# Positions over the last 184 key columns in place of 192, and the bias scanned into the tile of running sums

## The chip, the cores and the metric

The kernel runs on one core of a Trainium2 chip. The metric is the device time of one execution in microseconds (us); the time shown for a kernel is the median of several executions. The engines are named as the profile names them: PE is TensorE, DVE is VectorE, ACT is ScalarE, POOL is GpSimd, SP is SyncE.

## What is computed

One transformer block on x of shape (4, 1024, 256): a modulated layer norm, attention with contextual position encoding, a gated residual, and a mixture of eight experts with a second gated residual. The part that the change touches is the position term of the attention (16 heads of 64, so 64 pairs of batch and head, 1024 query rows each):

```
G = sigmoid(sim)                                    # sim = q k^T / 8, one row of 1024 keys
P = flip(cumsum(flip(G)))                           # position of a key: sum of G from it to the row's end
P = minimum(P, 63)
E = q @ pos_emb                                     # 64 values per row
sim = sim + w * E[ceil(P)] + (1 - w) * E[floor(P)]  # w = P - floor(P)
out = softmax(sim) @ v
```

P grows from the end of a row towards its beginning and is held at 63. Once it has reached 63, every key column before that has the same term E[63]. So only the last columns of a row need their positions followed, if P reaches 63 within them.

## The kernel before

Four stages follow each other. A prologue makes the modulated, normalised input. The stage called near attention (`near_attention`) does the attention, following positions over the last WINDOW = 192 key columns only. `coverage` then looks whether any row had not reached 63 within those columns; if so, a second, general attention over all 1024 columns runs, which otherwise is skipped. `feed_forward` does the output projection, the residuals and the experts.

**Units.** The near stage works in 128 units (32 pairs of heads x 2 heads x 2 halves of the 1024 rows). A unit holds NB = 4 tiles of 128 rows side by side in a tile's free dimension, so a row of 192 followed columns becomes 768 elements; with one separator column for each tile (WP = W + 1 = 193) it is 772. Eight units are one pass of a loop written out; the first and the last eight stand outside the loop, which makes 14 passes.

**The order** is written by hand for each engine in the functions named `slot`, and units overlap: in a slot, TensorE makes the scores of unit s, VectorE and GpSimd work on positions of unit s-1 (and on the row maxima of unit s), TensorE transposes or multiplies the logits of units s-2 and s-3, ScalarE takes their exponentials. TensorE also does the projections of the next pair, one to three steps a slot; for the four q and k steps VectorE makes the low part (`dve_low`, L506).

**VectorE's work of one slot**, in its order, for unit g:
- `dve_travel` (L459): two scans over the tile C, of 386 elements each, which sum 1 - G from a row's end, held from below so that the position never passes 63. It waits until the gates are there (H_ready) and until GpSimd has read the C before.
- `dve_row_top` (L546, L547, L550) for the unit before, then `dve_covered` (L466), which keeps the largest C of the first column, and `dve_far_top` (L513).
- `dve_guard` (L483): the integer part T of C, from C rounded by ScalarE (U).
- `dve_top` (L473, L476): maxima of the scores, columns 0 to 512 and 512 to FAR = 1024 - W, four times each.
- `dve_bits` (L490) twice: masks for the six bits of T.
- `dve_move` (L500) six times, for bits 5 down to 0: the table X, in which the 64 values of E repeat along the columns, is moved by 2^bit columns where the bit is set. Afterwards X holds the table's value for each column's position. A move of bit b covers 4 x (W - 2^b) elements.
- `dve_products` (L519, L521): X times the fractions wX and vX that GpSimd made (L446, L449).
- `dve_bias` (L528): one scan over wX and vX, all 772 elements, whose result is the position term; it is written over X.
- `dve_logits` (L536) four times: zs += position term, with the row's maximum. Each writes an accumulator, and the profile shows a second short instruction for it.

Then the next slot's `dve_travel` follows. ScalarE fills X with the table before the moves (`act_table`, L399), after a wait for the logits of the unit before. `Buffers` of the near stage are in `NearBuffers`; C and X are single tiles, not doubled.

Of the kernel before, what the change touches and what calls it, by code (L numbers as in the profile page):

```python
# [9 lines left out]
ALU = mybir.AluOpType  # L10
ACT = mybir.ActivationFunctionType
# [4 lines left out]
PTS = 64  # L16
# [7 lines left out]
LOWEST = -3.0e38  # L24
MAGIC = 12582912.0
CHUNKS = N // 128
RING = 4
WINDOW = 192


def ge(eng, sem, value):

    if isinstance(value, int) and value <= 0:
        return
    eng.wait_ge(sem, value)


def apart(eng, spare):

    eng.sem_inc(spare)  # L40
# [168 lines left out]
def near_attention(nc, m, blk, hT_d, Wq, Wkv, attnT_d, sums_d, consts, ffn):  # L209

    ident, spare = consts["ident"], consts["spare"]
    NB, W, ZW, WP = 4, WINDOW, 256, WINDOW + 1
    IW = NB * 128
# [5 lines left out]
    EX = ZW - W  # L219
# [4 lines left out]
    C_ready, covered, U_ready = sem("C_ready"), sem("covered"), sem("U_ready")  # L224
    T_ready, bytes_ready, bits_ready = sem("T_ready"), sem("bytes_ready"), sem("bits_ready")
    X_set, E0_set, moved = sem("X_set"), sem("E0_set"), sem("moved")
    w_made, v_made, w_times_X, v_times_X = sem("w_made"), sem("v_made"), sem("w_times_X"), sem("v_times_X")
    bias_ready, logits_summed = sem("bias_ready"), sem("logits_summed")
# [15 lines left out]
    HALVES = [slice(0, 2 * WP), slice(2 * WP, 4 * WP)]  # L244
    padded = lambda t: t[:, :].rearrange("p (t w) -> p t w", w=WP)
    gates = [padded(t) for t in m.gates]
    C, X, wX, vX = (padded(t) for t in (m.C, m.X, m.wX, m.vX))
    zs = [t[:, :].rearrange("p (t w) -> p t w", w=ZW) for t in m.zs]
    U = m.U[:, :].bitcast(I16).rearrange("p (t w h) -> p t w h", w=WP, h=2)[:, :, :, 0]
    T, T3 = (t[:, :].rearrange("p (t w) -> p t w", w=W) for t in (m.T, m.T3))  # L250
# [3 lines left out]
    def place(s):  # L254

        return s // UP % 2, s % UP // UH, s % UH
# [137 lines left out]
    def act_table(act, g, s):  # L394

        pp, h, part = place(s)
        rows = slice(part * NB, (part + 1) * NB)
        ge(act, logits_summed, g)
        act.activation(X[:, :, 0:W].rearrange("p t (r u) -> p t r u", u=PTS),  # L399
                       m.tbl[pp][:, rows, h, :].unsqueeze(2).broadcast_to([128, NB, W // PTS, PTS]), ACT.Copy).then_inc(X_set, 1)  # L400
        act.activation(vX[:, :, W - 1], m.tbl[pp][:, rows, h, 0], ACT.Copy).then_inc(E0_set, 1)

    def act_project(act, n, pp, i):
# [48 lines left out]
    def dve_travel(dve, g, s):  # L452

        dve.wait_ge(H_ready, (NB + 1) * (g + 1))
        ge(dve, v_made, NB * g)
        ge(dve, covered, g)
        for half in (1, 0):
            cols = HALVES[half]
            dve.tensor_tensor_scan(m.C[:, cols][:, ::-1], m.gates[s % 2][:, cols][:, ::-1], m.cap[:, cols][:, ::-1], 0.0,  # L459
                                   ALU.add, ALU.max).then_inc(C_ready, 1)  # L460
# [62 lines left out]
    def dve_bias(dve, g):  # L523

        dve.wait_ge(w_times_X, g + 1)
        dve.wait_ge(v_times_X, g + 1)
        dve.wait_ge(E0_set, g + 1)
        dve.tensor_tensor_scan(m.X[:, ::-1], m.wX[:, ::-1], m.vX[:, ::-1], 0.0, ALU.add, ALU.add).then_inc(bias_ready, 1)  # L528

    def dve_logits(dve, g, s):  # L530

        dve.wait_ge(bias_ready, g + 1)
        z = zs[s % 4]
        apart(dve, spare)
        for t in range(NB):
            last = dve.tensor_tensor_reduce(z[:, t, EX:ZW], z[:, t, EX:ZW], X[:, t, 0:W], 1.0, LOWEST, ALU.add, ALU.max,  # L536
                                            m.zmax[:, t:t + 1])
        last.then_inc(logits_summed, 1)

# [87 lines left out]
    def _(act):  # L627
# [3 lines left out]
        def slot(it, s, g):  # L631
# [27 lines left out]
            if mid:  # L659
                act_table(act, *mid)  # L660
# [27 lines left out]
    def _(dve):  # L688
# [3 lines left out]
        def slot(it, s, g):  # L692
# [14 lines left out]
            if mid:  # L707
                dve_travel(dve, *mid)
# [22 lines left out]
            if mid:  # L731
                dve_products(dve, mid[0])
                dve_bias(dve, mid[0])
                dve_logits(dve, *mid)
# [28 lines left out]
class NearBuffers:  # L763


    def __init__(self, nc, ctx):
        sb = lambda n, s, d=FP32: ctx.enter_context(nc.sbuf_tensor(f"n_{n}", s, d))
        pb = lambda n, w=512: ctx.enter_context(nc.psum_tensor(f"n_{n}", [128, w], FP32))
        two = lambda n, s, d=FP32: [sb(f"{n}{i}", s, d) for i in range(2)]
        self.sem = lambda n: ctx.enter_context(nc.semaphore(n))  # L770
        W, WP = WINDOW, WINDOW + 1
        self.hTb = two("hTb", [128, KC, N])
        self.wd = two("wd", [128, KC, 3, 128])
        self.raw = two("raw", [128, 512])
        self.hi, self.lo = two("hi", [128, 512], F32R), two("lo", [128, 512], F32R)
        self.qs = [two(f"qs{p}", [128, N], F32R) for p in range(2)]
        self.ks = [[[sb(f"ks{p}{h}{i}", [128, N], F32R) for i in range(2)] for h in range(2)] for p in range(2)]
        self.va = two("va", [128, CHUNKS, 2, DH + 1])
        self.tbl = two("tbl", [128, CHUNKS, 2, PTS])
        self.steps = sb("steps", [128, 2 * PTS])  # L780
        self.identR, self.onesR = sb("identR", [128, 128], F32R), sb("onesR", [128, 128], F32R)
        self.nf, self.rb = two("nf", [128, 4, 128], F32R), sb("rb", [128, 512], F32R)
        self.cap, self.C, self.U = sb("cap", [128, 4 * WP]), sb("C", [128, 4 * WP]), sb("U", [128, 4 * WP])
        self.gates = two("gates", [128, 4 * WP])
        self.X, self.wX, self.vX = sb("X", [128, 4 * WP]), sb("wX", [128, 4 * WP]), sb("vX", [128, 4 * WP])
        self.T, self.T3 = sb("T", [128, 4 * W]), sb("T3", [128, 4 * W], I32)
        self.high_bits, self.low_bits = sb("high_bits", [128, 4 * W], I32), sb("low_bits", [128, 4 * W], I32)
        self.zs = [sb(f"zs{i}", [128, N]) for i in range(4)]
        self.fmax, self.top, self.zmax = two("fmax", [128, 8]), sb("top", [128, 4]), sb("zmax", [128, 4])
        self.pr = [sb(f"pr{i}", [128, 512]) for i in range(RING)]  # L790
        self.oraw = two("oraw", [DH + 1, 512])
        self.pS, self.pT = [pb(f"pS{i}", N) for i in range(2)], [pb(f"pT{i}") for i in range(2)]
        self.pO, self.pM = pb("pO"), pb("pM")
# [33 lines left out]
def near_fill(nc, m, pos_emb, consts):  # L827

    W, WP = WINDOW, WINDOW + 1
    with ExitStack() as ctx:  # L830
# [702 lines left out]
def coverage(nc, m, consts, flag):  # L1533

    with ExitStack() as ctx:
# [6 lines left out]
        @block.vector  # L1542
        def _(dve):
            dve.tensor_scalar(missed[:, :], most[:, :], WINDOW - 1 - CAP + 0.5, None, ALU.is_gt).then_inc(compared, 1)
            dve.wait_ge(compared, 1)
            dve.reduce_max(m.zmax[:, 0:1], missed[:, :], AX).then_inc(compared, 1)
            dve.wait_ge(counted, 1)
            dve.tensor_copy(flag[0:1, 0:1], ps[0:1, 0:1]).then_inc(flagged, 1)
            dve.wait_ge(flagged, 1)
# [474 lines left out]
```

## Time and profile before

| | us |
|---|---|
| median of 3 runs | 3231.22 |
| lowest, highest | 3230.34, 3232.67 |
| the profiled execution | 3236.45 |
| its span, first to last instruction | 3234.8 |

Busy shares over the whole span: PE 93%, DVE 87%, ACT 55%, POOL 22%. The near stage takes from about 90 us to about 2780 us. The feed-forward stage follows to the end. The granted TensorE clock is 1.00 of full speed over the middle of the near stage and 0.98 over the whole span.

In the groups a line says: line, engine, operation, written tile <- read tiles, shapes, count | busy us, mean ns of one | idle time of the engine just before them, and what ended it. A tile of the near stage has the prefix n_. In a timeline a row has start and duration in us; two rows of one engine can overlap, since an instruction can start while the one before finishes.

### The profile page before, as it was taken

What the parts mean: (1) busy time and instruction counts of PE and PEld (TensorE: products, weight loads), DVE (VectorE), ACT (ScalarE), POOL (GpSimd) and SP (SyncE); (2) the same over time, 40 slices, a digit from 0 to 9 for tenths busy, and PEclk for the clock granted to TensorE, in tenths of its full rate; (3) what the DMA queues carried; (4) which work ended last, traced back from release to release, by engine and by line L of the source; (5) the groups of instructions that cost most, each with busy time, mean ns of one, the idle gap of its engine ahead of it and who ended that gap; (6) DMA issues with size and microseconds to landing.
All of it is one profiled execution on the core that took longest, in us unless ns stands there. A gap on an engine that the chain in (4) does not pass through costs nothing. (4 is left out here: it accounts for less than half of the span.)

```text
span 3234.8 us, 49442 instructions
## 1 busy us (share of the span) xinstructions
PE 3019.9 (93%) x11698; PEld 1818.2 (56%) x11698; DVE 2829.6 (87%) x5565; ACT 1787.4 (55%) x3734; POOL 704.1 (22%) x1160
## 2 busy tenths in 40 slices
PE   4599999999999999999999999999999999599998
PEld 3355555555556555555555555555555555255554
DVE  5499999999999999999999999999999999366666
ACT  1366656666666565656666656565666665233332
POOL 0022212222222122222222222122222222133333
PEclk8799999999999999999999999999999999799999
DMA  3422222222222222222222222222222210144452
GB/s 124 126 69 64 64 64 64 64 64 64 64 64 64 64 64 64 64 64 63 50 62 62 64 64 64 64 64 64 64 64 62 62 41 16 42 107 105 109 108 61
DMA packets 187265, 221.69 MB, mean 69 GB/s; under 512 B 21144, under 2 KB 123680, under 8 KB 182432
## 3 DMA queue, kind: packets, MB, share of 16 engines
q1 hardware_dynamic: 185504, 215.49, 26.5%
q0 software_dynamic: 1536, 4.20, 0.3%
q14 instruction: 205, 1.68, 0.2%
q8 instruction: 20, 0.33, 0.0%
HBM read 93.25 MB, written 25.69 MB: 37 GB/s over the span
## 5 line engine op out<-in xcount | busy, mean ns | idle before, releaser
L361 PE MATMUL n_pO<-n_pr,n_va 128*65 128x512 f32 x2048 | 1060.0, 599 | 75.3 <-ACT n_pr L431 50.2
L431 ACT ACTIVATE n_pr<-n_pT 128x512 f32<-128x512 f32 x1024 | 595.8, 596 | 449.5 <-PE n_pT L347 291.1
L343 PE MATMUL n_pT<-n_qs,n_ks 128*128 128x512 f32 x1536 | 776.9, 587 | 0.0
L446 POOL TENSOR_TENSOR n_wX<-n_T,n_C 128x192 f32<-128x192 f32 x512 | 290.8, 568 | 1886.8 <-DVE n_T L483 1461.5
L324 PE MATMUL n_pS<-n_ks,n_qs 128*128 128x512 f32 x2048 | 595.1, 413 | 26.7 <-DVE n_fmax L476 15.3
L343 PEld LDWEIGHTS n_pT<-n_qs,n_ks 128*128 128x128 f32 x1536 | 288.8, 190 | 391.3 <-issue 382.2
L500 DVE COPY_PREDICATED n_X<-n_low_bits,n_X 128x752 f32<-128x752 uint8 (+2 forms) x384 | 435.9, 1135 | 18.7
L361 PEld LDWEIGHTS n_pO<-n_pr,n_va 128*65 128x65 f32 x2048 | 255.8, 136 | 323.7 <-issue 118.4
L324 PEld LDWEIGHTS n_pS<-n_ks,n_qs 128*128 128x128 f32 x2048 | 361.5, 190 | 119.8 <-issue 61.1
L500 DVE COPY_PREDICATED n_X<-n_high_bits,n_X 128x640 f32<-128x640 uint8 (+2 forms) x384 | 390.4, 1017 | 0.9 <-ACT n_X L399 0.6
L473 DVE TENSOR_REDUCE n_fmax<-n_pS 128x1 f32<-128x512 f32 x512 | 346.3, 676 | 14.7 <-PE n_pS L324 14.7
L449 POOL TENSOR_TENSOR n_vX<-n_C,n_T 128x191 f32<-128x191 f32 x512 | 289.8, 566 | 239.2 <-DVE n_X L500 239.2
L386 ACT ACTIVATE n_U<-n_C 128x386 f32<-128x386 f32 x256 | 134.8, 527 | 301.0 <-DVE n_C L459 301.0
L347 PE MATMUL n_pT<-n_rb,n_onesR 128*128 128x512 f32 x768 | 300.9, 392 | 0.0
L299 PE MATMUL n_pM<-n_hTb,n_wd 128*128 128x512 f32 x512 | 246.2, 604 | 20.2 <-DMA n_wd<-in_L_attn_Wkv_dram 17.2
L459 DVE TENSOR_TENSOR_SCAN n_C<-n_gates,n_cap 128x386 f32<-128x386 f32 x256 | 231.8, 947 | 34.3 <-issue 34.1
L476 DVE TENSOR_REDUCE n_fmax<-n_pS 128x1 f32<-128x320 f32 x512 | 243.6, 476 | 0.0
L372 ACT ACTIVATE n_gates<-n_pS 128x192 f32<-128x192 f32 x512 | 169.9, 332 | 126.9 <-PE n_pS L324 125.8
L528 DVE TENSOR_TENSOR_SCAN n_X<-n_wX,n_vX 128x772 f32<-128x772 f32 x128 | 226.2, 1767 | 11.5
L1734 PE MATMUL pE<-w_ew,h2T 128*128 128x512 f32 x512 | 232.9, 598 | 0.0
L350 PE MATMUL n_pT<-n_rb,n_onesR 128*128 128x512 f32 x256 | 205.3, 802 | 0.0
L374 ACT ACTIVATE n_zs<-n_pS 128x256 f32<-128x256 f32 x512 | 196.0, 383 | 0.0
(135 smaller groups left out, 3845.7 us busy)
## 6 DMA issues: line engine op xcount, KB each, us to landing
n_hTb<-hT_scratch SPq DMA_DIRECT2D x32, 1024.0 KB, 4.9
n_ks<-n_hi SPq DMA_DIRECT2D x256, 128.0 KB, 2.4
n_ks<-n_lo SPq DMA_DIRECT2D x256, 128.0 KB, 2.4
n_qs<-n_hi SPq DMA_DIRECT2D x128, 128.0 KB, 2.3
n_qs<-n_lo SPq DMA_DIRECT2D x128, 128.0 KB, 2.4
attnT_scratch<-n_oraw SPq DMA_DIRECT2D x128, 128.0 KB
aT<-attnT_scratch SPq DMA_DIRECT2D x32, 512.0 KB, 4.6
rc<-recip_scratch SPq DMA_DIRECT2D x64, 256.0 KB, 8.6
```

The source lines that it names most:

```text
L299: last = pe.matmul(m.pM[:, :], w[:, k, "qk".index(what), :], x[:, k, half * 512:half * 512 + 512], start=(k == 0), stop=(k == KC - 1))
L324: last = pe.matmul(m.pS[(s * NB + t) % 2][:, half * 512:half * 512 + 512], m.qs[pp][h][:, part * IW + t * 128:part * IW + (t + 1) * 128], ...
L343: pe.matmul(bank[:, 0:IW], ks[:, c * 128:(c + 1) * 128], m.qs[pp][h][:, part * IW:(part + 1) * IW], start=(j == 0), stop=False)
L347: last = pe.matmul(bank[:, 0:IW], m.onesR[:, :], m.rb[:, :], start=False, stop=True)
L361: pe.matmul(m.pO[0:DH + 1, 0:IW], m.va[pp][:, c, h, :], m.pr[c % RING][:, 0:IW], start=(c == 0), stop=(c == CHUNKS - 1)).then_inc(pv_done, 1)
L431: act.activation(m.pr[c % RING][:, 0:IW], m.pT[c % 2][:, 0:IW], ACT.Exp).then_inc(exp_done, 1)
L446: gp.tensor_tensor(wX[:, t, 0:W], T[:, t, :], C[:, t, 0:W], ALU.subtract).then_inc(w_made, 1)
L449: gp.tensor_tensor(vX[:, t, 0:W - 1], C[:, t, 1:W], T[:, t, 0:W - 1], ALU.subtract).then_inc(v_made, 1)
L473: dve.reduce_max(m.fmax[s % 2][:, t:t + 1], sl[:, 0:512], AX)
L476: dve.reduce_max(m.fmax[s % 2][:, NB + t:NB + t + 1], sl[:, 512:FAR], AX).then_inc(S_max, 1)
L500: dve.copy_predicated(X[:, :, 0:W - sh], masks[bit][:, :, 0:W - sh], X[:, :, sh:W]).then_inc(moved, 1)
L1734: last = pe.matmul(pE[q][:, :], h[:, k, :], ew[:, k, 2 * q:2 * q + 2, :].rearrange("p e n -> p (e n)"), start=(k == 0), stop=(k == KC - 1))
```

## The change

WINDOW becomes 184, and with it every width derived from it: W = 184, WP = 185, FAR = 840. The separator columns, caps and the limit in `coverage` follow by the same formulas. Three things go with it:
- The table tile X needs whole repeats of 64 columns. It keeps 3 repeats (TURNS = 3, 192 columns a tile), all filled by ScalarE as before, and the kernel works on the last 184 columns of each.
- The scan of the position term now writes C, the tile of the running sums, whose content is no longer needed then, and the logits read C in place of X. The moves and products still use X.
- Two waits of VectorE on VectorE are added. The travel scans of a unit wait for the logits of the unit before (`logits_summed`), which read C now. The scan of the position term waits for `dve_covered` of its own unit, which read C's first column.

The order of the instructions on every engine is the same as before.

```diff
@@ -25,7 +25,8 @@
-WINDOW = 192
+WINDOW = 184
+TURNS = -(-WINDOW // PTS)
@@ -244,7 +245,9 @@
-    C, X, wX, vX = (padded(t) for t in (m.C, m.X, m.wX, m.vX))
+    C, wX, vX = (padded(t) for t in (m.C, m.wX, m.vX))
+    turns = m.X[:, :].rearrange("p (t w) -> p t w", w=TURNS * PTS)
+    X = turns[:, :, TURNS * PTS - W:TURNS * PTS]
@@ -396,8 +399,8 @@
-        act.activation(X[:, :, 0:W].rearrange("p t (r u) -> p t r u", u=PTS),
-                       m.tbl[pp][:, rows, h, :].unsqueeze(2).broadcast_to([128, NB, W // PTS, PTS]), ACT.Copy).then_inc(X_set, 1)
+        act.activation(turns.rearrange("p t (r u) -> p t r u", u=PTS),
+                       m.tbl[pp][:, rows, h, :].unsqueeze(2).broadcast_to([128, NB, TURNS, PTS]), ACT.Copy).then_inc(X_set, 1)
@@ -453,6 +456,7 @@
         dve.wait_ge(H_ready, (NB + 1) * (g + 1))
         ge(dve, v_made, NB * g)
+        ge(dve, logits_summed, g)
         ge(dve, covered, g)
@@ -525,7 +529,8 @@
         dve.wait_ge(E0_set, g + 1)
-        dve.tensor_tensor_scan(m.X[:, ::-1], m.wX[:, ::-1], m.vX[:, ::-1], 0.0, ALU.add, ALU.add).then_inc(bias_ready, 1)
+        dve.wait_ge(covered, g + 1)
+        dve.tensor_tensor_scan(m.C[:, ::-1], m.wX[:, ::-1], m.vX[:, ::-1], 0.0, ALU.add, ALU.add).then_inc(bias_ready, 1)
@@ -533,7 +538,7 @@
-            last = dve.tensor_tensor_reduce(z[:, t, EX:ZW], z[:, t, EX:ZW], X[:, t, 0:W], 1.0, LOWEST, ALU.add, ALU.max,
+            last = dve.tensor_tensor_reduce(z[:, t, EX:ZW], z[:, t, EX:ZW], C[:, t, 0:W], 1.0, LOWEST, ALU.add, ALU.max,
                                             m.zmax[:, t:t + 1])
@@ -782,7 +787,7 @@
-        self.X, self.wX, self.vX = sb("X", [128, 4 * WP]), sb("wX", [128, 4 * WP]), sb("vX", [128, 4 * WP])
+        self.X, self.wX, self.vX = sb("X", [128, 4 * TURNS * PTS]), sb("wX", [128, 4 * WP]), sb("vX", [128, 4 * WP])
```

## Rows read from the trace of the kernel before

**Rows 1.** The page: the span, and section 1, busy time of each engine.
```profile
span 3234.8 us, 49442 instructions
...
PE 3019.9 (93%) x11698; PEld 1818.2 (56%) x11698; DVE 2829.6 (87%) x5565; ACT 1787.4 (55%) x3734; POOL 704.1 (22%) x1160
```

**Rows 2.** Windows: length, then busy time (instructions) per engine, granted clock, DMA share, GB/s.
```profile
1000.00:2000.00 1000.00, 972.39 (x3865) 585.71 (x3864) 951.35 (x1743) 617.22 (x1308) 211.86 (x388) 1.00 0.24 62
```

**Rows 3.** Waits of VectorE, 150 to 2700 us: total us, times, longest.
```profile
DVE n_C L459 <- issue: 34.1, 13, 2.8
```

**Rows 4.** Timeline of VectorE: start, duration in us; three units' first scans, two extra subtractions.
```profile
1601.13 1.81 DVE L459 TENSOR_TENSOR_SCAN n_C<-n_gates,n_cap 128x386 f32<-128x386 f32 x2 [2.62 <-issue]
...
1620.87 1.81 DVE L459 TENSOR_TENSOR_SCAN n_C<-n_gates,n_cap 128x386 f32<-128x386 f32 x2
...
1661.37 1.81 DVE L459 TENSOR_TENSOR_SCAN n_C<-n_gates,n_cap 128x386 f32<-128x386 f32 x2
...
1666.78 0.82 DVE L506 TENSOR_TENSOR n_lo<-n_raw,n_hi 128x512 fp32r<-128x512 f32 x1
...
1668.47 0.68 DVE L506 TENSOR_TENSOR n_lo<-n_raw,n_hi 128x512 fp32r<-128x512 f32 x1
...
1682.24 1.81 DVE L459 TENSOR_TENSOR_SCAN n_C<-n_gates,n_cap 128x386 f32<-128x386 f32 x2
```

**Rows 5.** Groups of VectorE, shapes apart: count, busy us, mean ns, idle before.
```profile
L473 DVE TENSOR_REDUCE n_fmax<-n_pS 128x1 f32<-128x512 f32 x512 | 346.3, 676 | 14.7 <-PE n_pS L324 14.7
L476 DVE TENSOR_REDUCE n_fmax<-n_pS 128x1 f32<-128x320 f32 x512 | 243.6, 476 | 0.0
L459 DVE TENSOR_TENSOR_SCAN n_C<-n_gates,n_cap 128x386 f32<-128x386 f32 x256 | 231.8, 947 | 34.3 <-issue 34.1 <-ACT n_gates L379 0.2
L528 DVE TENSOR_TENSOR_SCAN n_X<-n_wX,n_vX 128x772 f32<-128x772 f32 x128 | 226.2, 1767 | 11.5
L500 DVE COPY_PREDICATED n_X<-n_low_bits,n_X 128x760 f32<-128x760 uint8 x128 | 164.1, 1282 | 0.1
L536 DVE CUSTOM_DVE_ANT_0 n_zs<-n_zs,n_X 128x192 f32<-128x192 f32 x512 | 153.2, 355 | 29.3 <-DVE n_X L528 29.3
...
L500 DVE COPY_PREDICATED n_X<-n_high_bits,n_X 128x704 f32<-128x704 uint8 x128 | 123.8, 967 | 0.1
L519 DVE SCALAR_TENSOR_TENSOR n_wX<-n_wX,n_X 128x768 f32<-128x768 f32 x128 | 122.7, 958 | 4.4
...
L500 DVE COPY_PREDICATED n_X<-n_high_bits,n_X 128x640 f32<-128x640 uint8 x128 | 114.9, 898 | 0.6 <-ACT n_X L399 0.6
...
L490 DVE TENSOR_SCALAR n_low_bits<-n_T 128x768 int32<-128x768 int32 x128 | 70.3, 549 | 0.0
...
L871 DVE TENSOR_SCALAR n_cap<-n_T 128x193 f32<-128x193 int32 x4 | 1.0, 261 | 0.1
```

**Rows 6.** Timeline of VectorE, the end of the unit before 1661.37.
```profile
1657.26 0.95 DVE L521 SCALAR_TENSOR_TENSOR n_vX<-n_vX,n_X 128x764 f32<-128x764 f32 x1
1658.30 1.77 DVE L528 TENSOR_TENSOR_SCAN n_X<-n_wX,n_vX 128x772 f32<-128x772 f32 x1
1660.25 0.36 DVE L536 CUSTOM_DVE_ANT_0 n_zs<-n_zs,n_X 128x192 f32<-128x192 f32 x1 [0.19 <-DVE n_X L528]
...
1661.10 0.35 DVE L536 CUSTOM_DVE_ANT_0 n_zs<-n_zs,n_X 128x192 f32<-128x192 f32 x1
1661.37 0.08 DVE L536 DVE_READ_ACCUMULATOR2_ANT n_zmax<- 128x1 f32 x1
```

**Rows 7.** Timeline of VectorE in the feed-forward stage, a wait behind an accumulator read.
```profile
3091.16 0.08 DVE L1852 DVE_READ_ACCUMULATOR sel<-prg 128x1 f32 x1
3091.27 0.16 DVE L1853 SCALAR_TENSOR_TENSOR ws<-ws 128x1 f32<-128x1 f32 x1
```

**Rows 8.** Groups of TensorE, 1601.1 to 1765.6 us, the one with the idle time.
```profile
L361 PE MATMUL n_pO<-n_pr,n_va 128*65 128x512 f32 x128 | 66.2, 598 | 4.6 <-ACT n_pr L431 2.8 <-ACT n_oraw L437 1.6
```

**Rows 9.** Timeline of VectorE, the longest of these gaps that was looked at.
```profile
1597.30 0.36 DVE L536 CUSTOM_DVE_ANT_0 n_zs<-n_zs,n_X 128x192 f32<-128x192 f32 x1 [0.54 <-DVE n_X L528]
```

## The prediction

> **What bounds the kernel now.** I read the page's busy shares first: PE is busy for 93% of the span and DVE for 87% [rows 1]. Both are candidates. In the middle of the near stage the windows give 972 and 951 us of 1000, ScalarE 617 and GpSimd 212 [rows 2]. A share cannot decide between the first two, so I looked at who waits. Of the 2550 us looked at in the near stage, VectorE spends 34.1 us in front of the travel scans on "issue", in 13 places of at most 2.8 us [rows 3]: that is the turn of the loop, at the first scan of a pass. On other engines it hardly waits at all; its larger groups show idle times of 0.0 to 14.7 us in total, or on VectorE itself [rows 5]. TensorE, on the other hand, shows idle time behind ScalarE in each pass [rows 8].
>
> The better evidence is the length of a unit on VectorE. From the first scan of one unit to that of the next: 1620.87 - 1601.13 = 19.74 us in a unit without a low-part subtraction (L506), and 1682.24 - 1661.37 = 20.87 us in one with two [rows 4]. The difference is 1.13 us, about what two subtractions add to VectorE's list: 0.82 + 0.68 = 1.50 us, less some overlap at their ends [rows 4]. TensorE has two projection steps in each of these two units (v in the first, k in the second). The unit's length follows VectorE's list, without holes. So **VectorE is the bound** of the near stage, with TensorE close behind, and what is taken off a unit of VectorE comes off 128 times, until TensorE's room is used up.
>
> **Shorter instructions.** For every operation the cost has a fixed part and a slope, and only the slope shrinks. I take slopes between two sizes of one operation where rows have them [rows 5].
> - Scans: (1767 - 947) / (772 - 386) = 2.12 ns an element. A unit loses 2 x 16 in the travel scans and 32 in the bias scan, 64 elements: 136 ns.
> - Moves: (967 - 898) / (704 - 640) = 1.08 ns. Each of six loses 4 x 8 = 32 elements, together 192: 207 ns. The move of 760 elements takes 1282 ns, some 250 above this slope; what makes it long does not scale with size as far as the rows tell, and I leave it in place.
> - Guard and the two products: no second size of this operation. The reductions give (676 - 476) / (512 - 320) = 1.04 ns an element. 3 x 32 x 1.04 = 100 ns.
> - Masks: (549 - 261) / (768 - 193) = 0.50 ns. 2 x 32 x 0.50 = 32 ns.
> - Logits: at 1.04 ns, 4 x 8 x 1.04 = 33 ns.
> - Against this, the second score maximum grows from 320 to 328 columns, since it takes the columns that are no longer followed: 4 x 8 x 1.04 = 33 ns more.
>
> Sum: 136 + 207 + 100 + 32 + 33 - 33 = 475 ns a unit, x 128 = **60.8 us**. If the times shrank in proportion to size instead (mean of the three move rows 1.49 ns an element, scans 2.45 and 2.29, guard and products 1.25, masks 0.71, logits 1.85), it would be 286 + 152 + 120 + 46 + 59 - 33 = 630 ns or 81 us; a bound, since fixed parts are plain in the rows. The lower bound, with the moves at 1.04 and the mask slope at half, is 450 ns or 58 us. ScalarE (gates, rounding, bytes) and GpSimd (fractions) shorten too, by 4%, beside VectorE and worth nothing: both have room [rows 2]. The table fill stays at 768 elements. TensorE's work is unchanged.
>
> **The added wait before the travel scans.** Today the first scan starts at 1661.37, at the same time as the accumulator read of the last logits instruction, which ends at 1661.45 [rows 4, 6]: the instructions overlap. With the wait for logits_summed the scan starts only when that read has finished and its signal has come round. Three rows price it. In the feed-forward stage an instruction waits for exactly such a read: it ends at 3091.24 and the next starts at 3091.27, 0.03 us later [rows 7]. Behind L521, L528 waits for it and then passes one more wait that is long satisfied (E0_set): 11.5 us over 128, 0.09 us each [rows 5, 6]. Behind the scan L528 the logits start 29.3 / 128 = 0.23 us later [rows 5]. So the cost is the lost overlap 0.08 plus 0.03 to 0.23: between 0.11 and 0.31 us. The new wait has the form of L528's (a blocking one, then a satisfied `covered`), so I take 0.08 + 0.09 = 0.17 us. It counts in 128 - 13 = 115 units, because at the loop's turn the 2.6 us of issue [rows 3] cover it: 115 x 0.17 = **19.6 us lost** (12.7 to 35.7). Queued behind the waiting scan are all of VectorE's work and, through C, ScalarE's rounding, which VectorE wants back for its guard instruction; nothing overtakes, so the delay is felt in full and once.
>
> **The wait for covered before the bias scan** is satisfied long before: its signal comes from L466, which runs right behind the travel scans, at the start of the unit. It only adds one more wait to pass after the blocking one. One such in L528's gap against none in rows 7 makes 0.09 - 0.03 = 0.06 us; the gap before L519, which also has one behind the blocking wait, is only 4.4 / 128 = 0.03 us [rows 5]. Bounds 0 and 0.06, I take 0.03: 128 x 0.03 = **3.8 us lost** (0 to 7.7).
>
> **Other places.** The scan writes C and not X: same size, same engine, no cost by any row. X comes free earlier, but its refill still waits for the same signal and is not late now (0.6 us in total before the first move [rows 5]). X's rows are 192 apart and not 193, which I cost at nothing. The limit in `coverage`: on the reference's inputs I summed the gates of all 65,536 rows over their last 184 columns; the smallest sum is 69.1 (71.4 over 192), against 63, so no row is missed and the general attention stays skipped.
>
> **A rule against the row.** The Trainium skill, page "VectorE: DVE Perf Modes", section "The DRAIN you can't avoid", says that between chained Vector instructions the pipeline empties in any case, so that a semaphore between them costs nothing extra. Here rows 6 and 4 show overlap without a wait and rows 5 and 7 gaps with one; they speak against it. By the rule the new waits would be free and the gain the whole 60.8 us; it is the first rival below.
>
> **The sum.** The profiled execution is 3236.45 us, 1.65 over its span and 5.2 over the median; the stretches are the same. 60.8 - 19.6 - 3.8 = 37.4 us. 3236.45 - 37.4 = 3199.0, and from the median 3231.2 - 37.4 = **3194 us**, the number that I give.
>
> **The rivals.**
> - The waits are free (8%). The instructions merely overlap in the record and the pace is set by something that a wait does not touch. Against it: the gaps of rows 5 to 7. For it: 0.03 us in rows 7 is small. Gain 58 to 61 us, 3231.2 - 60.8 = 3170.
> - TensorE takes over (12%). In one pass of eight units it shows 4.6 us of idle time, of which 1.6 hang on its own chain over the output copy (n_oraw) and 2.8 on ScalarE [rows 8]. If only this 2.8 us and 0.2 of rest can be taken up, the cap is 3.0 x 16 = 48 us, above the forecast's 37. But its ends are modelled and part of that idle time belongs to the loop's turn; with half reachable the cap is 24 us, giving 3207. For it: 972 us busy in 1000. It decides once VectorE saves more than about 0.19 us a unit.
> - The moves do not get shorter (8%), because what makes some of them long (1282 ns for 760 elements) is not their size, or the table's new row distance costs as much. Without the 207 ns the saving is 268 x 128 = 34.3, less 23.4 = 11 us: 3220.
> - Slower (5%): the signal behind the last logits instruction takes long. The gap behind L528 was 0.54 us in a single unit [rows 9], its mean 0.23. At 0.08 + 0.54 in all 115 units the wait costs 71 us, with the second wait at 7.7 it is 79 against 61 saved: +18, 3249. It turns the sign from 0.47 us a unit on.
> - The general attention runs (1%): at least another near stage, 128 x 20.3 = 2600 us more (20.3 is the middle of the two units [rows 4]), so over 5830.
>
> **Chances and range.** The forecast has 66%, with its bounds: gain at least 58 - 35.7 - 7.7 = 15, giving 3217, and at most 81 - 12.7 = 68, giving 3163, which proportional shrinking alone reaches. Taking in the free waits and TensorE's cap and leaving the last tail outside, the range is 3170 to 3218 and leaves out the slower case, the general path and most of the case of the moves. About 0.2%, or 6.5 us, is what can be told from no change: faster means under 3224.8. That holds for the forecast, the first two rivals and most of the third: 0.89. Same: 0.05, slower: 0.06.
>
> **What would show it.** Right: units of about 19.4 us without subtraction (19.74 - 0.475 + 0.17 + 0.03) and 20.6 with two; scans of 913 and 1699 ns; a gap of about 0.1 us before the first travel scan, where rows 6 have none. Wrong: VectorE with idle time before L473 on PE's scores (TensorE's cap), moves as long as before (third rival), a gap over 0.4 us before the travel scan (slower), or no gap at all with the unit at 19.27 us (free waits).

## The result, and the profile after

| | before | changed |
|---|---|---|
| median, us | 3231.94 (4 runs) | 3187.12 (4 runs) |
| lowest, highest | 3230.34, 3233.36 | 3186.19, 3189.58 |
| the profiled execution | 3236.45 | 3187.12 |
| its span | 3234.8 | 3185.4 |

The ratio is 0.9863, with a 95% interval of 0.9846 to 0.9880: 44.8 us less, where 37.4 less (3194 us) was forecast. The general attention did not run.

The page of the changed kernel, the span and the engines' busy times (compare [rows 1]):

```profile
span 3185.4 us, 49683 instructions
...
PE 2997.8 (94%) x11698; PEld 1822.5 (57%) x11698; DVE 2752.7 (86%) x5565; ACT 1776.9 (56%) x3734; POOL 686.2 (22%) x1160
```

VectorE's busy time fell by 76.9 us, the span by 49.4. So the instructions shrank by more than the time did, and something was added between them. The groups of VectorE, shapes apart, are those of [rows 5]; the columns are count, busy us, mean ns, idle time before and what ended it:

```profile
L477 DVE TENSOR_REDUCE n_fmax<-n_pS 128x1 f32<-128x512 f32 x512 | 348.0, 680 | 20.2 <-PE n_pS L327 19.9
L480 DVE TENSOR_REDUCE n_fmax<-n_pS 128x1 f32<-128x328 f32 x512 | 248.5, 485 | 0.0
L463 DVE TENSOR_TENSOR_SCAN n_C<-n_gates,n_cap 128x370 f32<-128x370 f32 x256 | 223.9, 916 | 60.6 <-issue 32.7 <-DVE n_zmax L541 19.0 <-ACT n_gates L375 8.6
L533 DVE TENSOR_TENSOR_SCAN n_C<-n_wX,n_vX 128x740 f32<-128x740 f32 x128 | 217.7, 1700 | 11.4
L504 DVE COPY_PREDICATED n_X<-n_low_bits,n_X 128x728 f32<-128x728 uint8 x128 | 154.8, 1210 | 0.1
L541 DVE CUSTOM_DVE_ANT_0 n_zs<-n_zs,n_C 128x184 f32<-128x184 f32 x512 | 149.0, 347 | 24.7 <-DVE n_C L533 24.7
L504 DVE COPY_PREDICATED n_X<-n_high_bits,n_X 128x704 f32<-128x704 uint8 x128 | 142.7, 1115 | 0.1
...
L523 DVE SCALAR_TENSOR_TENSOR n_wX<-n_wX,n_X 128x736 f32<-128x736 f32 x128 | 118.5, 926 | 4.4
...
L504 DVE COPY_PREDICATED n_X<-n_high_bits,n_X 128x672 f32<-128x672 uint8 x128 | 117.2, 916 | 0.1
...
L504 DVE COPY_PREDICATED n_X<-n_high_bits,n_X 128x608 f32<-128x608 uint8 x128 | 107.8, 842 | 4.2 <-DVE n_low_bits L494 3.0 <-ACT n_X L402 1.0
L510 DVE TENSOR_TENSOR n_lo<-n_raw,n_hi 128x512 fp32r<-128x512 f32 x128 | 93.4, 730 | 27.2 <-ACT n_hi L414 27.2
...
L494 DVE TENSOR_SCALAR n_low_bits<-n_T 128x736 int32<-128x736 int32 x128 | 68.3, 534 | 0.0
...
L517 DVE TENSOR_TENSOR n_top<-n_fmax 128x4 f32<-128x4 f32 x128 | 20.9, 164 | 6.4 <-issue 5.2
```

Three things are to be seen. The scans fell from 947 and 1767 to 916 and 1700 ns, near the slope. The moves fell by much more than theirs: 1282 to 1210, 967 to 916, 898 to 842. And the travel scans have 60.6 us of idle time in front of them where they had 34.3, most of the difference put down to VectorE's own n_zmax, the accumulator of the logits. The 8.6 us put down to ScalarE's gates are the same gap under another name: of the 115 travel scans outside the loop's turn 100 start 0.20 us after the last accumulator read ends, and in one that names L375 (the scan at 1632.39, shown further down) the unit's own gates had been finished at 1623.09; L375 there writes the next unit's. One such place in the timeline, the counterpart of [rows 6]:

```profile
1591.76 0.35 DVE L541 CUSTOM_DVE_ANT_0 n_zs<-n_zs,n_C 128x184 f32<-128x184 f32 x1
1592.03 0.08 DVE L541 DVE_READ_ACCUMULATOR2_ANT n_zmax<- 128x1 f32 x1
1592.32 1.75 DVE L463 TENSOR_TENSOR_SCAN n_C<-n_gates,n_cap 128x370 f32<-128x370 f32 x2 [0.20 <-DVE n_zmax L541]
```

The accumulator read starts at 1592.03, the scan at 1592.32. In [rows 4, 6] both start at 1661.37.

### The profile page after: what moved, and what is told of

Its sections match the earlier page's. It is cut to its first block and busy times, and to the rows that moved or that the text cites. A ratio compares the mean times of both kernels' runs of the same rounds, so it can differ in the third digit from the quotient of the medians.

```text
span 3185.4 us, 49683 instructions
## 1 busy us (share of the span) xinstructions
PE 2997.8 (94%) x11698; PEld 1822.5 (57%) x11698; DVE 2752.7 (86%) x5565; ACT 1776.9 (56%) x3734; POOL 686.2 (22%) x1160
## 5 line engine op out<-in xcount | busy, mean ns | idle before, releaser
L449 POOL TENSOR_TENSOR n_wX<-n_T,n_C 128x184 f32<-128x184 f32 x512 | 282.0, 551 | 1857.8 <-DVE n_T L487 1444.2
L504 DVE COPY_PREDICATED n_X<-n_low_bits,n_X 128x720 f32<-128x720 uint8 (+2 forms) x384 | 411.7, 1072 | 18.7
L504 DVE COPY_PREDICATED n_X<-n_high_bits,n_X 128x608 f32<-128x608 uint8 (+2 forms) x384 | 367.8, 958 | 4.4 <-DVE n_low_bits L494 3.0
L477 DVE TENSOR_REDUCE n_fmax<-n_pS 128x1 f32<-128x512 f32 x512 | 348.0, 680 | 20.2 <-PE n_pS L327 19.9
L452 POOL TENSOR_TENSOR n_vX<-n_C,n_T 128x183 f32<-128x183 f32 x512 | 279.9, 547 | 237.8 <-DVE n_X L504 237.8
L463 DVE TENSOR_TENSOR_SCAN n_C<-n_gates,n_cap 128x370 f32<-128x370 f32 x256 | 223.9, 916 | 60.6 <-issue 32.7
L389 ACT ACTIVATE n_U<-n_C 128x370 f32<-128x370 f32 x256 | 131.1, 513 | 232.2 <-DVE n_C L463 232.2
L375 ACT ACTIVATE n_gates<-n_pS 128x184 f32<-128x184 f32 x512 | 166.3, 325 | 154.3 <-PE n_pS L327 153.9
L480 DVE TENSOR_REDUCE n_fmax<-n_pS 128x1 f32<-128x328 f32 x512 | 248.5, 485 | 0.0
L533 DVE TENSOR_TENSOR_SCAN n_C<-n_wX,n_vX 128x740 f32<-128x740 f32 x128 | 217.7, 1700 | 11.4
```

What stands on the lines that cost most here:

```text
L449: gp.tensor_tensor(wX[:, t, 0:W], T[:, t, :], C[:, t, 0:W], ALU.subtract).then_inc(w_made, 1)
L452: gp.tensor_tensor(vX[:, t, 0:W - 1], C[:, t, 1:W], T[:, t, 0:W - 1], ALU.subtract).then_inc(v_made, 1)
L477: dve.reduce_max(m.fmax[s % 2][:, t:t + 1], sl[:, 0:512], AX)
L480: dve.reduce_max(m.fmax[s % 2][:, NB + t:NB + t + 1], sl[:, 512:FAR], AX).then_inc(S_max, 1)
L504: dve.copy_predicated(X[:, :, 0:W - sh], masks[bit][:, :, 0:W - sh], X[:, :, sh:W]).then_inc(moved, 1)
```

## The experiments

Seven kernels ran. Theory A of the expectations is that the added wait for the logits costs about 0.3 us in each unit (the stall); rival B is that waits are free; theory C and rival D are about why some moves are long. The times in the table are medians.

| kernel | us | against before (3233.3) |
|---|---|---|
| scan into C, window 192 | 3257.66 | 1.0077 (1.0061 to 1.0094) |
| window 184, scan into X | 3168.48 | 0.9795 (0.9779 to 0.9812) |
| window 184, two tiles C | 3162.33 | 0.9778 (0.9761 to 0.9794) |
| before, GpSimd at once | 3315.11 | 1.0249 (1.0232 to 1.0266) |
| changed, one maximum first | 3228.69 | 0.9982 (0.9972 to 0.9991) |
| window 176, two tiles C | 3138.15 | 0.9707 (0.9690 to 0.9723) |
| two tiles C, next maximum before the logits | 3292.28 | 1.0182 (1.0165 to 1.0199) |

### The scan into C alone

```diff
-WINDOW = 184
+WINDOW = 192
```
(against the changed kernel)

> The changed kernel with WINDOW back at 192: only the scan into C, X's rows 192 apart, and the two added waits are left of the change. Theory A (the wait for the logits costs a stall of about 0.24 us plus 0.08 us of lost overlap in 115 units, the extra wait before the bias scan next to nothing): 37 us slower than before, 3265 to 3272, the time split into 0.2 to 0.3 us gaps before the travel scans. My sum on record would give 23 us, 3255. Rival B (waits cost nothing, the pipeline empties anyway): 3230 to 3235. On the moves: if X's new row distance made them shorter than forecast in the changed kernel (20 to 39 ns each beyond the slope), they are shorter than before here too, 6 moves by about 160 ns a unit, and the whole is only some 17 us slower, 3248; if size or GpSimd did it, they keep their 898, 967, 1185, 1074, 1282 and 1050 ns.

Measured: 3257.66 us against 3233.34 of before, 24.3 us slower. The half of the change that concerns the tile is a loss by itself; the window brings all of the gain. The groups:

```profile
L463 DVE TENSOR_TENSOR_SCAN n_C<-n_gates,n_cap 128x386 f32<-128x386 f32 x256 | 232.3, 949 | 60.5 <-issue 32.5 <-DVE n_zmax L541 27.4 <-ACT n_gates L382 0.2
...
L504 DVE COPY_PREDICATED n_X<-n_low_bits,n_X 128x760 f32<-128x760 uint8 x128 | 164.1, 1282 | 0.1
L541 DVE CUSTOM_DVE_ANT_0 n_zs<-n_zs,n_C 128x192 f32<-128x192 f32 x512 | 153.2, 355 | 24.6 <-DVE n_C L533 24.6
L504 DVE COPY_PREDICATED n_X<-n_high_bits,n_X 128x736 f32<-128x736 uint8 x128 | 149.8, 1170 | 0.1
...
L504 DVE COPY_PREDICATED n_X<-n_high_bits,n_X 128x704 f32<-128x704 uint8 x128 | 122.0, 953 | 0.1
...
L504 DVE COPY_PREDICATED n_X<-n_high_bits,n_X 128x640 f32<-128x640 uint8 x128 | 112.3, 878 | 0.0
```

Idle time before the travel scans is 60.5 us in place of 34.3, so 26.2, and with the lost overlap of 115 x 0.08 = 9.2 the wait costs 35 us. That is near theory A's 37, but the whole missed its 3265 to 3272 and came out near the 3255 of the recorded sum, because three things give back. The agreement with the sum is luck: its price of the wait was too low by as much as these three give. The moves sum to 6399 ns a unit in place of 6456 (878 for 898, 953 for 967, 1170 for 1185, 760 elements unchanged at 1282): 57 ns x 128 = 7.3 us, with X's rows 192 apart in place of 193. If row distance is the cause, it gave a third of the 160 ns a unit that was expected of it. And the idle time before the logits fell from 29.3 to 24.6 and that before L555 from 18.7 to 13.4, 10 us together, while L517 got 5 more with the releaser "issue". Two stalls of about 0.4 us in each pass of the loop have changed their place: some of the 26 us before the travel scans are these. They are seen in the changed kernel, a gap of 0.57 us and one of 0.37 where other units have 0.20 and none:

```profile
1572.63 1.75 DVE L463 TENSOR_TENSOR_SCAN n_C<-n_gates,n_cap 128x370 f32<-128x370 f32 x2 [2.42 <-issue]
...
1575.33 0.16 DVE L517 TENSOR_TENSOR n_top<-n_fmax 128x4 f32<-128x4 f32 x1 [0.37 <-issue]
...
1612.53 1.75 DVE L463 TENSOR_TENSOR_SCAN n_C<-n_gates,n_cap 128x370 f32<-128x370 f32 x2 [0.57 <-DVE n_zmax L541]
...
1632.39 1.75 DVE L463 TENSOR_TENSOR_SCAN n_C<-n_gates,n_cap 128x370 f32<-128x370 f32 x2 [0.20 <-ACT n_gates L375]
...
1652.81 1.75 DVE L463 TENSOR_TENSOR_SCAN n_C<-n_gates,n_cap 128x370 f32<-128x370 f32 x2 [0.20 <-ACT n_gates L375]
```

They come once a pass at a fixed place, as the 2.4 us of "issue" do, so I take them for the supply of instructions and not for the semaphore. That is argued from their regularity, not shown by a run. 26.2 + 9.2 - 7.3 - 4.7 - 5.3 + 5.0 = 23.1 us, against 19.3 in the spans of the two profiled executions (3254.1 - 3234.8) and 24.3 in the medians.

### The window alone

```diff
-WINDOW = 192
+WINDOW = 184
...
-        act.activation(X[:, :, 0:W].rearrange("p t (r u) -> p t r u", u=PTS),
+        first = W % PTS
+        act.activation(X[:, :, 0:first], m.tbl[pp][:, rows, h, PTS - first:PTS], ACT.Copy).then_inc(X_set, 1)
+        act.activation(X[:, :, first:W].rearrange("p t (r u) -> p t r u", u=PTS),
...
-            dve.wait_ge(X_set, g + 1)
+            dve.wait_ge(X_set, 2 * g + 2)
```
(against the kernel before)

> The window at 184 alone: the scan writes X as before, no added waits; ScalarE fills the table in two pieces (4 x 56 and 4 x 128 elements), since X's rows are 185 apart. Theory A: without the stall of 0.32 us a unit it is 37 us faster than the changed kernel, 3146 to 3155. Rival (TensorE's room is used up, cap of 24 to 48 us of gain over before): 3183 to 3207, and VectorE shows idle time on scores before its maxima. Rival B (waits free): 3187 like the changed kernel. Moves: with row distance as the cause of their shortness they are 20 to 39 ns longer than the changed kernel's 842, 916, 1115, 1014, 1210, 993 ns; with size or GpSimd as the cause, equal within 10 ns.

Measured: 3168.48 us, 64.9 less than before and 19 less than the changed kernel. Theory A's 3146 to 3155 was missed by 13 us. Its groups:

```profile
L461 DVE TENSOR_TENSOR_SCAN n_C<-n_gates,n_cap 128x370 f32<-128x370 f32 x256 | 223.2, 913 | 35.0 <-issue 34.8 <-ACT n_gates L379 0.2
L530 DVE TENSOR_TENSOR_SCAN n_X<-n_wX,n_vX 128x740 f32<-128x740 f32 x128 | 217.6, 1700 | 11.5
L502 DVE COPY_PREDICATED n_X<-n_low_bits,n_X 128x728 f32<-128x728 uint8 x128 | 156.2, 1220 | 0.1
L538 DVE CUSTOM_DVE_ANT_0 n_zs<-n_zs,n_X 128x184 f32<-128x184 f32 x512 | 148.9, 347 | 29.3 <-DVE n_X L530 29.3
L502 DVE COPY_PREDICATED n_X<-n_high_bits,n_X 128x704 f32<-128x704 uint8 x128 | 145.1, 1134 | 0.1
...
L502 DVE COPY_PREDICATED n_X<-n_high_bits,n_X 128x608 f32<-128x608 uint8 x128 | 110.5, 863 | 7.1 <-ACT n_X L401 6.9 <-DVE n_low_bits L492 0.2
L508 DVE TENSOR_TENSOR n_lo<-n_raw,n_hi 128x512 fp32r<-128x512 f32 x128 | 93.5, 730 | 27.2 <-ACT n_hi L413 27.2
```

The stall is gone (35.0 us before the travel scans, 34.8 of them the loop's turn). The moves took 863, 932, 1134, 1022, 1220 and 1009 ns, 6180 together, where the changed kernel has 842, 916, 1115, 1014, 1210 and 993, 6090: with X's rows 185 apart each is 8 to 21 ns longer than with 192, so the row distance seems to be worth 90 ns a unit or 11.5 us here. The expectation held in its sign, but only one of the six moves reached the 20 to 39 ns of it. Row distance was not changed alone: ScalarE also fills the table in two pieces here. The stall is not what shortens them, since the kernel with two tiles C, which has none, keeps rows 192 apart and takes 6089 ns. The run also shows that 276 of the 366 ns by which the moves shrank in the changed kernel come with the window alone, more than the slope's 207. The bias scan's idle time is 11.5 us here and 11.4 in the changed kernel: **the added wait for covered costs nothing**.

Why only 19 of the stall's 35 us were won: the idle time before the travel scans is 25.6 us less and the overlap gives 9.2, but the moves take 11.5 back, the idle time before the first move 2.9, the gap before the logits 4.6 and the one before L552 5.3, while L515 waits 5.0 less and the maxima 1.2. That makes 16.7, against 16.6 us between the spans (3185.4 and 3168.8).

### Two tiles C, no wait for the logits

```diff
-    C, wX, vX = (padded(t) for t in (m.C, m.wX, m.vX))
+    Cs, (wX, vX) = [padded(t) for t in m.C], (padded(t) for t in (m.wX, m.vX))
...
-        ge(dve, logits_summed, g)
         ge(dve, covered, g)
...
-        dve.tensor_tensor_scan(m.C[:, ::-1], m.wX[:, ::-1], m.vX[:, ::-1], 0.0, ALU.add, ALU.add).then_inc(bias_ready, 1)
+        dve.tensor_tensor_scan(m.C[s % 2][:, ::-1], m.wX[:, ::-1], m.vX[:, ::-1], 0.0, ALU.add, ALU.add).then_inc(bias_ready, 1)
```
(against the changed kernel; all other uses of C take the tile of the unit's parity)

> The changed kernel with two tiles C, used by turns, so that the travel scans need not wait for the logits of the unit before; the wait for covered before the bias scan stays. Theory A: the travel scan again starts with the last accumulator read, its idle time falls from 60.6 to about 34 us, and the kernel gains 27 + 9 = 36 us over the changed one, 3150 to 3157. My recorded price (19.6 us): 3168. Rival TensorE: as TensorE has only some 15 us of idle time behind ScalarE left, VectorE's gain turns into waits before L477 and the kernel stays above 3170. Rival B: 3187.

Measured: 3162.33 us, 24.8 less than the changed kernel's 3187.12 (the kernel before stood 1.4 higher in this comparison). The travel scans' idle time:

```profile
L477 DVE TENSOR_REDUCE n_fmax<-n_pS 128x1 f32<-128x512 f32 x512 | 347.4, 678 | 21.1 <-PE n_pS L327 21.0
...
L463 DVE TENSOR_TENSOR_SCAN n_C<-n_gates,n_cap 128x370 f32<-128x370 f32 x256 | 223.2, 914 | 33.3 <-issue 33.1 <-ACT n_gates L382 0.2
```

33.3 us, all but 0.2 the loop's turn: 27.3 us less, and the overlap of 9.2 us is back. Of these 36 some 25 reached the end (23 in the spans): more than the recorded price of 19.6 us, which gave 3168, and less than theory A's, whose 3150 to 3157 was missed by 5 us. VectorE's idle time fell by 16.6 us in all, so 10.7 of the 27.3 came up in other places. Hardly any of that is TensorE's (21.1 us before the maxima against 20.2); VectorE waits 7.8 us for ScalarE's table before the first move where it waited 1.0, 4.3 for the bytes where it waited 1.1, and "issue" shows 5.3 us before L470 in place of the 5.2 before L517. I read this as ScalarE's steps coming due earlier than it can make them; no run took that apart.

### GpSimd's fractions in one stretch

```diff
-        if t >= 2:
-            gp.wait_ge(moved, 6 * g + 2 * t - 3)
         gp.tensor_tensor(wX[:, t, 0:W], T[:, t, :], C[:, t, 0:W], ALU.subtract).then_inc(w_made, 1)
-        if t >= 2:
-            gp.wait_ge(moved, 6 * g + 2 * t - 2)
```
(against the kernel before)

> The kernel before with one change: GpSimd no longer waits for the moves between its fractions, so all eight of a unit run in one stretch after T, beside the maxima, masks and the first move, and none beside the moves of bits 3 to 0. Theory C (a GpSimd instruction beside a VectorE instruction that reads two tiles lengthens it): the moves of 736 and 760 elements fall from 1185 and 1282 to about 1000 and 1030 ns, and what now runs beside GpSimd (masks, L506, first move of 640) gets longer by as much or less; the time within 10 us of before. Rival D (the length of these moves is their own, by shift or mask byte): 1185 and 1282 stay within 15 ns.

Measured: 3315.11 us, 82 slower, where no more than 10 was expected. Three groups of the kernel before that [rows 5] does not show:

```profile
L500 DVE COPY_PREDICATED n_X<-n_high_bits,n_X 128x736 f32<-128x736 uint8 x128 | 151.7, 1185 | 0.1
...
L506 DVE TENSOR_TENSOR n_lo<-n_raw,n_hi 128x512 fp32r<-128x512 f32 x128 | 101.5, 793 | 28.4 <-ACT n_hi L411 28.4
L490 DVE TENSOR_SCALAR n_high_bits<-n_T 128x768 int32<-128x768 int32 x128 | 76.3, 596 | 1.1 <-ACT n_T L392 0.9
```

The groups of this run:

```profile
L469 DVE TENSOR_REDUCE n_fmax<-n_pS 128x1 f32<-128x512 f32 x512 | 346.7, 677 | 13.8 <-PE n_pS L324 13.8
...
L496 DVE COPY_PREDICATED n_X<-n_high_bits,n_X 128x640 f32<-128x640 uint8 x128 | 164.3, 1284 | 0.0
...
L496 DVE COPY_PREDICATED n_X<-n_low_bits,n_X 128x760 f32<-128x760 uint8 x128 | 131.9, 1031 | 0.1
...
L496 DVE COPY_PREDICATED n_X<-n_high_bits,n_X 128x736 f32<-128x736 uint8 x128 | 127.9, 999 | 0.1
...
L502 DVE TENSOR_TENSOR n_lo<-n_raw,n_hi 128x512 fp32r<-128x512 f32 x128 | 113.7, 888 | 28.6 <-ACT n_hi L411 28.6
L486 DVE TENSOR_SCALAR n_low_bits<-n_T 128x768 int32<-128x768 int32 x128 | 112.2, 877 | 0.0
```

Theory C's mechanism is right, within 1 ns of the lengths it gave: moves with no GpSimd work beside them take 999 (736 elements) and 1031 ns (760), down from 1185 and 1282. So the odd lengths of [rows 5] are not the shift's. But what now runs beside GpSimd pays more: the mask instructions go from 549 to 877 and 596 to 838 ns, the first move from 898 to 1284, the second from 967 to 1057, L506 (L502 here) from 793 to 888. Moves together 6426 in place of 6456, masks + 570, the subtraction + 95: 635 ns a unit, 81 us, which is the whole loss. The maxima, which read PSUM, do not notice (677 for 676 ns). That is what the waits of GpSimd for single moves are for: they put its third and fourth pair of fractions under the maxima. The Trainium skill, page "SBUF — State Buffer", section "SBUF: two separate sides", has VectorE and GpSimd share one pair of ports that one of them holds for a whole instruction; the same page, section "Who interferes with whom", says of a `tensor_reduce` that it never contends. The rows agree that the reduction keeps its time and that moves, masks and L506 pay beside GpSimd, with 386 ns on one move as the largest price; whether one engine is shut out for a whole instruction they do not show.

### One maximum between the logits and the travel scans

```diff
             before = unit(it, s, g, 2)
+            top(0)
             if mid:
                 dve_travel(dve, *mid)
...
-            top(0)
             top(1)
```
(against the changed kernel)

> The changed kernel with one VectorE step moved: the first row maximum of the next unit (0.68 and 0.49 us, scores in PSUM, no use of C) stands between the logits and the travel scans in place of behind the guard. The wait for the logits is still there, but its signal has 1.1 us to come round. Theory A (the gap of 0.20 us and the lost overlap of 0.08 us are the latency of VectorE's own signal): the gap before the travel scans goes, 25 us faster than the changed kernel, about 3162, if TensorE's scores are there in time. Rival (the wait costs by its mere presence, as one more thing to pass): stays at 3187. Second rival (the scores of the next unit are not ready then): the gap turns into one before the maximum, 3187 or above.

Measured: 3228.69 us, 41.6 slower than the changed kernel, where theory A had it 25 us faster. The groups:

```profile
L463 DVE TENSOR_TENSOR_SCAN n_C<-n_gates,n_cap 128x370 f32<-128x370 f32 x256 | 222.6, 912 | 0.2 <-DVE n_zmax L541 0.2
...
L504 DVE COPY_PREDICATED n_X<-n_high_bits,n_X 128x608 f32<-128x608 uint8 x128 | 117.0, 914 | 0.0
L494 DVE TENSOR_SCALAR n_low_bits<-n_T 128x736 int32<-128x736 int32 x128 | 108.0, 843 | 0.0
```

A stretch of the same kernel's timeline, VectorE, from the last accumulator read to the travel scans (start, duration in us):

```profile
1636.64 0.08 DVE L541 DVE_READ_ACCUMULATOR2_ANT n_zmax<- 128x1 f32 x1
1636.64 0.69 DVE L477 TENSOR_REDUCE n_fmax<-n_pS 128x1 f32<-128x512 f32 x1
1637.24 0.49 DVE L480 TENSOR_REDUCE n_fmax<-n_pS 128x1 f32<-128x328 f32 x1
1637.65 1.74 DVE L463 TENSOR_TENSOR_SCAN n_C<-n_gates,n_cap 128x370 f32<-128x370 f32 x2
```

Theory A held for the wait: its idle time is 0.2 us in all, and the scan starts 0.08 us before the maximum ahead of it ends. So a wait whose signal has had 1.1 us to come costs nothing; the price is the time until the signal is there, and not the presence of the wait. The kernel lost all the same, by what the previous experiment shows: with one maximum fewer behind the guard instruction, the masks (534 to 843 ns) and part of the first moves (842 to 914) slid beside GpSimd's first fractions. 309 ns for the second mask, 247 for the first (558 to 805), 72 for the first move and 54 for L510 (730 to 784) are 0.68 us a unit, 87 us. The stall that was saved gives back some 35, which leaves 52 where 41.6 was lost. Counted by the engine, VectorE was busy for 72.1 us more (2824.8 against 2752.7, overlaps counted once) and idle for 29.5 less, together the 42.6 us between the spans; how the other 10 us are shared out among overlaps and gaps was not followed.

### The same eight columns once more

```diff
-WINDOW = 184
+WINDOW = 176
```
(against two tiles C)

> Two tiles C and WINDOW = 176 (the smallest sum of gates over the last 176 columns is 65.9 on these inputs, so the general attention stays skipped): the same eight columns taken off once more, from a kernel without the stall. If VectorE is still the bound: the same 0.475 us by slopes plus some 0.08 us of less time beside GpSimd in 128 units, 60 to 70 us off 3162, 3092 to 3102. If TensorE takes over (it is busy for 986 of 1000 us with two tiles C at 184): at most its idle time, 14 us in 1000, so 25 to 38 us off, 3125 to 3137, with VectorE idle before its row maxima on scores and before the first move on ScalarE's table.

Measured: 3138.15 us, 24.2 less than with 184 columns, and the fastest kernel here; it is 1 us outside the 3125 to 3137 that was expected if TensorE takes over. The stretch of 1000 us in the middle of the near stage (columns as in [rows 2]):

```profile
1000.00:2000.00 1000.00, 989.92 (x4003) 611.14 (x4001) 931.00 (x1813) 632.86 (x1355) 205.10 (x400) 1.00 0.25 65
```

The waits of VectorE, 150 to 2700 us: total us, times, longest:

```profile
DVE n_fmax L477 <- PE n_pS L327: 38.5, 66, 0.9
```

The instructions shrank as before (scans 882 and 1633 ns, the move of bit 1 1155), but VectorE now stands 38.5 us in 66 places before its maxima, waiting for TensorE's scores; it was 7.2 us in 19 places with 184 columns. TensorE is busy for 990 of 1000 us. This is the mechanism of the prediction's second rival, TensorE's cap, one step beyond the change. The limit in `coverage` holds here by a smaller margin: the smallest sum is 65.9 against 63 on these inputs, and other inputs would run the general attention sooner.

### The next unit's maximum before the logits

```diff
                 dve_bias(dve, *mid)
+            if not isinstance(it, int) or it * UB + s + 1 < G:
+                dve_top(dve, g + 1, (s + 1) % UB, 0)
+            if mid:
                 dve_logits(dve, *mid)
```
(against two tiles C; the first maximum is taken from its old place)

> Two tiles C at 184, and the first row maximum of the next unit moved in between the scan of the position term and the logits that wait for it. It covers the 0.19 us of idle time and 0.08 us of lost overlap there. VectorE's list becomes 0.27 us a unit shorter: 30 us off 3162, 3132, if the scores of the next unit are there by then. They are ready only about when the scan of the position term ends (before: scores done about 1639.0 us, scan ended 1639.8 us), so the rival is that VectorE waits for TensorE there and for as long as it gained: 3155 to 3175, idle time before the maxima up from 21 to over 50 us.

Measured: 3292.28 us, 130 slower than with two tiles C, far outside both expectations. The waits of VectorE, same columns:

```profile
DVE n_fmax L477 <- PE n_pS L327: 88.5, 89, 1.5
```

Two groups over the whole run:

```profile
L477 DVE TENSOR_REDUCE n_fmax<-n_pS 128x1 f32<-128x512 f32 x512 | 348.4, 680 | 106.1 <-PE n_pS L327 105.8
...
L494 DVE TENSOR_SCALAR n_low_bits<-n_T 128x736 int32<-128x736 int32 x128 | 108.0, 843 | 0.0
```

The rival's mechanism is there, 88.5 us in 89 places on scores that are not made yet (up to 1.5 us). The gap before the logits did go (24.3 to 0.6 us), but the masks and the first move are as long as in the experiment with one maximum first (843 and 918 ns), again some 0.68 us a unit or 87 us. 87 + 85 more of waiting for scores (105.8 against 21.0) - 24 - 10 of overlap = 138, against 130 measured. The first fault is that the maximum is asked for before its scores are made, the second that it is missing in the place where it covered GpSimd.

## Why the prediction was right

The mechanism was right: VectorE bounds the near stage, a narrower window shortens its list, and the added wait for the logits takes a part back. The sum came within 7.4 us and inside the range, and that it came so near is in part luck: two of its terms were mis-sized, in opposite directions. With the gain alone as it measured, the forecast would have been 20 us off, and with the wait alone 23.

- **VectorE is the bound**: right. The time went with VectorE's list in all kernels up to 184 columns without a moved maximum, and TensorE's share rose from 972 of 1000 us [rows 2] to 982 in the changed kernel, 986 with two tiles C and 990 with 176 columns, where it began to hold the pace.
- **Scans, guard, products, logits**: right. The three scans fell by 31 + 31 + 67 = 129 ns (forecast 136), guard and products by 97 (100), the logits by 32 (33). The maxima grew by 9 for the added columns, as said, and by 4 for the others, 52 ns a unit and not 33.
- **Moves**: the step that was too small. 366 ns a unit in place of 207. The slope from 640 to 704 elements was sound for 736 and 760: it gives 1002 and 1027 ns, and with no GpSimd beside them they took 999 and 1031; what I "left in place", the 250 ns on top of the move of 760, is time beside GpSimd's instructions, and it shrank too. I put that down to less time beside them, which no run took apart: GpSimd's fractions became 17 to 19 ns shorter (568 to 551, 566 to 547) and the second maxima that cover them 9 ns longer. That made 276 with the window alone. The other 90 ns go with X's row distance of 192, which I had costed at nothing with no row for it; no run changed the distance alone. Why 192 should be better than 193 or 185 no run tells.
- **Masks and L506**: the masks fell by 53 and not 32 ns, and L506, which I had not counted, by 63 at unchanged size (793 to 730). Both stand in the stretch in which GpSimd works. I take it for the same cause, which the experiment with GpSimd in one stretch supports (L506's counterpart took 888 ns there) but does not show for this change.
- Together 129 + 366 + 97 + 53 + 32 + 63 - 52 = 688 ns a unit, **88 us in place of 60.8**.
- **The wait for the logits**: the second step that was mis-sized. Idle time before the travel scans rose by 26.3 us, and 9.2 us of overlap were lost: **35.5 us in place of 19.6**, at the upper bound of 35.7. In most units the gap is 0.20 us where I had taken 0.09 from L528; the row that it is like is the gap of the logits behind their scan (0.19 in [rows 6]). Taken by itself the wait costs 0.20 + 0.08 = 0.28 us in 115 units, 32 us; the rest is some 5 us of a stall that was elsewhere before, less 1.4 us at the loop's turn (34.1 to 32.7).
- **The wait for covered**: nothing in place of 3.8 us (11.5 and 11.4 us before the scan).
- Other idle times of VectorE moved by +5.5 (L477, TensorE's scores), +5.0, +3.6, -5.3 and -4.6 us, together +4.2. 88 - 35.5 - 4.2 = 48 us, against 49.4 in the spans.
- **The rivals**: free waits are refuted by the scan into C alone (24.3 us slower) and by two tiles C (24.8 us faster). The rule of the Trainium skill that a semaphore between chained Vector instructions costs nothing (page "VectorE: DVE Perf Modes", section "The DRAIN you can't avoid") does not hold in this place: 0.28 us a unit. TensorE's cap did not bind at 184 columns, and its price of 24 to 48 us was wrong: the kernels with 184 columns and no stall gained 65 and 71 us, and 176 columns gained 95. The prediction took TensorE's busy time for its work, but the same 11698 matmuls were busy for 3019.9 us before, 2997.8 in the changed kernel and 2969.9 with 176 columns, at granted clocks of 0.980, 0.980 and 0.981, so idle time is not all the room that it has. The moves did get shorter. The slower case would have needed a gap of 0.4 us in every unit; the 0.54 us of [rows 9], which it rests on, is of the kind that comes once in eight units: 14 of the 128 gaps before the logits were 0.54 to 0.56 us.
- **The signs that were named**: the scans took 916 and 1700 ns (913 and 1699 said). The unit from 1572.63 to 1592.32 us lasted 19.69 us (19.4 said), 0.37 of it a stall, and the one with two subtractions from 1632.39 to 1652.81 us 20.42 (20.6 said).

## What to carry to other kernels

VectorE's wait on its own last signal cost 0.28 us in each unit here. A second buffer or an independent instruction in between took it away, and the latter pays only if that instruction was not hiding something where it stood. Before costing a size change on VectorE, ask of each instruction that is longer than its neighbours whether GpSimd runs beside it: here that excess did not follow the slope of the size. And split a change into its halves: here one half (the window) gave 65 us and the other (the tile) took 19 to 24 of them back.

## What the runs showed of the hardware

- Beside a GpSimd instruction that reads and writes SBUF, a predicated copy of 640 elements took 1284 ns in place of 898 and a masking instruction of 768 elements 877 in place of 549, while a reduction out of PSUM kept its 676 ns. GpSimd pays as well: its fractions took 767 and 745 ns in the mean, where they took 568 and 566 in the kernel before.
- VectorE's next instruction started 0.28 us later when it waited for the signal of the accumulator read just before it (0.20 us idle, 0.08 us of lost overlap), and not at all later when 1.1 us of other work stood in between.
- TensorE's busy time for the same 11698 matmuls was 3019.9 us in the kernel before and 2969.9 in the fastest one, at granted clocks of 0.980 and 0.981.
- A predicated copy of rows of a tile was 8 to 21 ns shorter with rows 192 elements apart than with 185, and up to 20 shorter than with 193. Other things differed between these kernels too, so the row distance is the likely cause and not a shown one.
- Stalls of about 0.4 us with the releaser "issue", or within a gap before a waiting instruction, come once in eight units and change their place with the code.
